# Head 0 stacked by the engines, the units of quads 1 to 3 in the heads' steps, and key heads copied by ScalarE

## The chip, the cores and the metric

The kernel runs as one program on the eight cores of a Trainium2 chip. The cores don't talk to each other: cores 0 to 3 (one die) share one batch element, cores 4 to 7 (the other die) share the other. Each core computes the keys of its whole batch element and takes a quarter of its queries. The metric is the device time in microseconds of the slowest core. A run's time is somewhat longer than the span from the first to the last instruction of that core.

## The reference

A macaron layer in fp32 on x of 2 x 1024 x 128: half a feed-forward part, attention with 16 heads of 64, and the same half feed-forward part again.

```
x = x + 0.5 * ffn(layernorm(x))
x = x + attn(layernorm(x))          # 16 heads of 64, rotary q and k, causal softmax, wq wk wv wo with biases
x = x + 0.5 * ffn(layernorm(x))
ffn:  xr, xk = mixes of x and the token before it
      out = sigmoid(xr @ Wr.T) * (relu(xk @ Wk.T)**2 @ Wv.T)
```

## The kernel before

**Tiling.** Each core has 8 key blocks of 128 tokens and 33 query tokens of each block (32 of its own and one in front, which the second feed-forward part needs): 264 queries. Four heads make a quad. For a quad there are three *units* of work: `UNIT_Q`, the queries (264 columns), and two key units of 512 tokens each. A unit is two projections (even and odd dimensions of four heads, 128 partitions), each of three matmuls, since weights and tokens are held as a rounded head and the rest that rounding leaves (`ws`, `xs`, `xq`). From each projection VectorE makes two products with the rotary tables (`products`, L681). GpSimd adds them in pairs (L441), ScalarE rounds the sums to heads (`round_unit`, L534) and GpSimd subtracts to get the rests (L445). These parts lie in `parts_q` and `parts_k`, whose rows are (head, dimension).

**Stacking.** Attention wants each head's dimensions on 64 or 128 partitions. SyncE's DMA queue moves them: `stack_queries(g)` goes through HBM (`q_scratch`) to `QS` and `QB`, and `stack_keys(h)` makes four DMAs to `KS` (heads of both halves, rests of both halves, L350) and two to `KB` (the heads again, L353). Every DMA of this kind keeps the queue for some 0.6 us. `KS` and `KB` are rings of five heads.

**Loop over heads.** `first_scores(h, part)` (L916, with mask strips L926) puts KS x QS of a head into score banks in three parts. VectorE takes maxima (`maximum`, L710), TensorE transposes them (`transpose_max`, L953), VectorE reduces (L715), TensorE turns them back (`max_rows`, L959), and `shift_rows` (L727) writes the negated maxima into rows of `QB`. `second_scores(h)` (L937) adds KB x QB, whose extra rows subtract the maximum. ScalarE takes the exponentials (L552). `weigh_tokens` (L974) multiplies them with the normalized tokens, ScalarE copies that to `Y` (`copy_weighted`, L559), and `project_out` (L991) multiplies with `VO`, the product of the value and output weights of a head.

**Order.** It is written out by hand for each engine. *Step h* is what TensorE does from `second_scores(h)` to `second_scores(h + 1)`: the second scores of h, the weighing of h - 1 in three parts, `first_scores(h + 1, 2)`, `first_scores(h + 2, 0)`, `transpose_max(h + 1)`, `max_rows(h + 1)`, `first_scores(h + 2, 1)` and `project_out(h - 2)`. Six units (quads 0 and 1) are projected ahead of the loop, which starts with `first_scores(0)`; the six of quads 2 and 3 are in the steps 1, 2, 3, 5, 6 and 7 (`UNIT_AT`). One unit, `QUICK_UNIT`, is added up by VectorE rather than GpSimd (L692, L696). ScalarE's order in step h is: three exponentials of h, `begin_max(h + 2)` (L543), the rounding of the unit of step h - 1 if there is one, `copy_weighted(h - 1)`.

**Ahead of the units.** After the load of x come the first layer norm, its transposes, and the feed-forward part in three groups of tokens; then the second layer norm (`norm_scale` on GpSimd, L386 and L389; `normalize` on VectorE, L601), its transposes (L816) and the split of the tokens into heads and rests (L516, L517, L661, L663). GpSimd's queue has between these: the wait for wv, wo and bv (`value_weights_loaded`), one subtraction over the value weights of all heads (L408), the 32 products of TensorE that make VO (L872), and four weight rests (L416).

Of the kernel before, what the change touches and what calls it, by code (L numbers as in the profile page):

```python
# [21 lines left out]
P = 128  # L22
# [42 lines left out]
AUX = 32  # L65
# [5 lines left out]
UNIT_Q = 0  # L71
FIRST_BANKS = (MAX_BANK, PROJ_BANK, Y_BANK)


FIRST_UNITS = [(g, u) for g in range(2) for u in range(UNITS)]
FIRST_FILLS = 2 * len(FIRST_UNITS)
QUICK_UNIT = (0, 2)

UNIT_AT = {QUAD * g - 7 + u: (g, u) for g in range(2, QUADS) for u in range(UNITS)}
# [19 lines left out]
def unit_no(quad, unit):  # L99
    return UNITS * quad + unit  # L100


def pool_units(quad, unit):

    return unit_no(quad, unit) + 1 - ((quad, unit) > QUICK_UNIT)


def macaron(nc, x_in, halo_in, w_in, b_in, wv_in, wo_in, bv_in, bo_in, rope_k_in, rope_q_in, wr_t, wk_t, wv_t, mu_in,
            mask_in, tiles_in, first_in, out):
    ctx = ExitStack()  # L110
    with ctx:
# [46 lines left out]
        KB = sb("KB", [AUX + DK, K_RING, S], F32R)  # L158
        QS = sb("QS", [P, Q_RING, NQ], F32R)
        QB = sb("QB", [AUX + DK, Q_RING, NQ], F32R)  # L160
# [5 lines left out]
        wvo = parts_k[0:DK, 1, :, :].rearrange("p a n -> p (a n)").rearrange("p (a h e) -> p a h e", a=2, h=H)  # L166
        bv = sb("bv", [DK, H])
# [20 lines left out]
        tables_loaded = sem("tables_loaded")  # L188
        constants_set = sem("constants_set")
        filler_set = sem("filler_set")  # L190
# [36 lines left out]
        quick_sums_ready = sem("quick_sums_ready")  # L227
        quick_rests_ready = sem("quick_rests_ready")
# [3 lines left out]
        kb_loaded = [sem(f"kb_loaded{a}") for a in range(K_RING)]  # L232
# [44 lines left out]
        def unit_parts(quad, unit, part):  # L277
            if unit == UNIT_Q:
                return parts_q[:, part, :]
            return parts_k[:, quad % 2, part, (unit - 1) * CHUNK:unit * CHUNK]  # L280
# [9 lines left out]

        def units_done(quad, unit):
            return 2 * unit_no(quad, unit) + 2
# [4 lines left out]
        def _(sp):  # L297
# [8 lines left out]
            sp.dma_start(b_all[:, :, :], b_in).then_inc(weights_loaded, 16)  # L306
            for n, source in enumerate((wv_in, wo_in)):
                sp.dma_start(wvo[:, n, :, :], source).then_inc(value_weights_loaded, 16)
            sp.dma_start(bv[:, :], bv_in).then_inc(value_weights_loaded, 16)
            sp.dma_start(rope_q[:, :, :], rope_q_in).then_inc(tables_loaded, 16)  # L310
            sp.dma_start(rope_k[:, :, :], rope_k_in).then_inc(tables_loaded, 16)
# [3 lines left out]
            sp.dma_start(bo[:, :], bo_in).then_inc(mask_loaded, 16)  # L315

            def stack_queries(g):

                sp.wait_ge(part_rests_ready, 2 * pool_units(g, UNIT_Q))
                for h in range(QUAD):  # L320
                    rows = slice(HALF * h, HALF * (h + 1))
                    sp.dma_start(q_dram[g, h].rearrange("a p n -> p a n"),
                                 parts_q[rows, :, :]).then_inc(q_stored, 16)
                sp.wait_ge(q_stored, 16 * QUAD * (g + 1))
# [3 lines left out]
                slots = slice(QUAD * (g % 2), QUAD * (g % 2 + 1))  # L328
                heads = q_dram[g, :, 0:2].rearrange("h a p n -> (a p) h n")
                rests = q_dram[g, :, 2:4].rearrange("h a p n -> (a p) h n")  # L330
                sp.dma_start(QS[0:DK, slots, :].bitcast(F32), heads).then_inc(q_loaded[g % 2], 16)
                sp.dma_start(QS[DK:P, slots, :].bitcast(F32), heads).then_inc(q_loaded[g % 2], 16)
                sp.dma_start(QB[AUX:AUX + DK, slots, :].bitcast(F32), rests).then_inc(q_loaded[g % 2], 16)

            def stack_keys(h):
# [3 lines left out]
                if h % QUAD == 0:  # L339
                    sp.wait_ge(part_heads_ready, units_done(g, UNITS - 1))  # L340
# [3 lines left out]
                for a in range(4):  # L344
                    if h == 0 and a == 2:
                        sp.wait_ge(part_rests_ready, 2 * pool_units(0, 1))
                        sp.wait_ge(quick_rests_ready, 2)
                    elif h % QUAD == 0 and a == 2:
                        sp.wait_ge(part_rests_ready, 2 * pool_units(g, UNITS - 1))
                    sp.dma_start(KS[HALF * a:HALF * (a + 1), slot, :].bitcast(F32),  # L350
                                 parts_k[rows, g % 2, a, :]).then_inc(k_loaded[slot], 16)
                for a in range(2):
                    sp.dma_start(KB[AUX + HALF * a:AUX + HALF * (a + 1), slot, :].bitcast(F32),  # L353
                                 parts_k[rows, g % 2, a, :]).then_inc(kb_loaded[slot], 16)

            for g in range(QUADS):
                stack_queries(g)
                for h in range(QUAD * g, QUAD * (g + 1)):
                    stack_keys(h)
                if g == 0:  # L360

                    sp.wait_ge(residual_updated, 3)
                    sp.dma_start(x1_dram[:, 1:PITCH, :].rearrange("s p e -> p s e"),
                                 X[0:PIECE, 0:BLOCKS, :]).then_inc(x1_stored, 16)
                    sp.dma_start(x1_dram[:, 0, :], X[0:BLOCKS, HALO_TILE, :]).then_inc(x1_stored, 16)
                    sp.wait_ge(x1_stored, 32)
                    sp.dma_start(XQ[:, :, :], x1_dram.rearrange("s p e -> (s p) e").rearrange("(t p) e -> p t e", p=QT)
                                 ).then_inc(xq_loaded, 16)
# [783 lines left out]
```

## Time and profile before

| | us |
|---|---|
| median of 3 runs | 185.05 (184.89 to 188.21) |
| the profiled execution: time | 184.38 |
| its span (slowest core, 5) | 182.6 |
| spans of the eight cores | 179.2 to 182.6 |
| TensorE busy, matmul | 147.0 (81%) |
| VectorE busy | 124.5 (68%) |
| ScalarE busy | 61.8 (34%) |
| GpSimd busy | 67.7 (37%) |
| first projection of a unit | 41.75 |
| first scores of head 0 | 60.70 |
| second scores of head 0 | 67.31 |
| second scores of head 15, about | 161.4 |

Times within the execution are microseconds from the first instruction of core 5. A row of a timeline gives its start, its duration (of all merged instructions), engine, line, operation, output and inputs, how many instructions it merges, and in brackets the idle time before it with what ended it. Granted clock 1.00 is TensorE's level of 2.4 GHz and 0.50 that of 1.2 GHz.

### The profile page before, as it was taken

What the parts mean: (1) busy time and instruction counts of PE and PEld (TensorE: products, weight loads), DVE (VectorE), ACT (ScalarE), POOL (GpSimd) and SP (SyncE); (2) the same over time, 40 slices, a digit from 0 to 9 for tenths busy, and PEclk for the clock granted to TensorE, in tenths of its full rate; (3) what the DMA queues carried; (4) which work ended last, traced back from release to release, by engine and by line L of the source; (5) the groups of instructions that cost most, each with busy time, mean ns of one, the idle gap of its engine ahead of it and who ended that gap; (6) DMA issues with size and microseconds to landing.
All of it is one profiled execution on the core that took longest, in us unless ns stands there. A gap on an engine that the chain in (4) does not pass through costs nothing.

```text
span 182.6 us, 3009 instructions; the slowest of 8 cores (179.2 to 182.6 us)
## 1 busy us (share of the span) xinstructions
PE 147.0 (81%) x1000; PEld 127.5 (70%) x1000; DVE 124.5 (68%) x347; ACT 61.8 (34%) x139; POOL 67.7 (37%) x82
## 2 busy tenths in 40 slices
PE   0269976128727678999999999999999999999891
PEld 0144766017516476987999999999999999998561
DVE  1978825676999387477796989896676766744432
ACT  3045315110331345312534533446334233334011
POOL 3630199232966826430749530848300000000100
PEclk9999999655895555599999999999999999999999
DMA  4999920000359995569976699957698700000001
GB/s 129 241 175 230 357 84 7 0 0 0 76 132 248 220 215 126 151 150 247 240 180 178 153 264 221 208 146 178 139 203 180 172 2 4 0 0 4 0 0 30
DMA packets 12834, 24.15 MB, mean 132 GB/s; under 512 B 2728, under 2 KB 8979, under 8 KB 12435
## 3 DMA queue, kind: packets, MB, share of 16 engines
q1 hardware_dynamic: 12819, 23.96, 54.8%
q8 instruction: 8, 0.13, 0.3%
q14 instruction: 7, 0.06, 0.1%
HBM read 8.93 MB, written 2.43 MB: 62 GB/s over the span
## 4 chain that ended last, share of the span: by engine, by line
PE 50%; DMA 14%; SPq 14%; DVE 8%; POOL 6%; issue 4%; ACT 1%; DVEq 0%
PE PS L974 18%; DMA bv<-in_bv 8%; PE PS L991 7%; SPq L350 6%; PE PS L937 6%; PE PS L916 6%; PE PS L902 4%; DMA KS<-parts_k 3%; PE PS L953 3%; SPq L353 3%; DVE rt L681 2%; DMA q_scratch<-parts_q 2%; PE PS L822 2%; POOL parts_k L408 2%; DVE rt L692 2%
## 5 line engine op out<-in xcount | busy, mean ns | idle before, releaser
L974 PE MATMUL PS<-early,XN 128*128 128x264 f32 (+7 forms) x256 | 46.4, 316 | 0.0
L710 DVE TENSOR_TENSOR early<-PS,early 128x231 f32<-128x231 f32 (+6 forms) x112 | 32.8, 293 | 13.3 <-PE PS L926 7.8
L974 PEld LDWEIGHTS PS<-early,XN 128*128 128x128 f32 x256 | 38.0, 193 | 2.0
L441 POOL TENSOR_TENSOR rt<-rt 128x512 f32<-128x512 f32 (+1 forms) x22 | 23.4, 1083 | 21.0 <-DVE rt L681 21.0
L916 PE MATMUL PS<-QS,KS 128*128 128x264 f32 (+7 forms) x128 | 28.7, 330 | 1.1 <-DMA KS<-parts_k 1.1
L552 ACT ACTIVATE early<-PS 128x496 f32<-128x496 f32 (+1 forms) x48 | 21.0, 503 | 16.5 <-PE PS L937 16.5
L916 PEld LDWEIGHTS PS<-QS,KS 128*128 128x128 f32 x128 | 22.1, 215 | 2.3 <-issue 1.4
L681 DVE SCALAR_TENSOR_TENSOR rt<-PS,b_all,rope_k 128x512 f32<-128x512 f32 x32 | 22.2, 743 | 2.0 <-PE PS L902 1.8
L902 PE MATMUL PS<-xs,ws 128*128 128x512 f32 x48 | 17.6, 504 | 5.1 <-DVE rt L681 5.1
L445 POOL TENSOR_TENSOR parts_k<-rt,parts_k 128x512 f32<-128x512 f32 x14 | 18.0, 1306 | 7.7 <-ACT parts_k L534 7.7
L543 ACT ACTIVATE early<-PS 128x264 f32<-128x264 f32 x16 | 6.3, 392 | 39.6 <-PE PS L926 39.6
L937 PE MATMUL PS<-QB,KB 96*128 96x264 f32 (+7 forms) x128 | 18.7, 291 | 0.2 <-DVE QB L727 0.2
L816 PE MATMUL PS<-ident,XN 128*128 128x128 f32 (+2 forms) x18 | 4.5, 382 | 17.5 <-DVE XN L601 17.5
L937 PEld LDWEIGHTS PS<-QB,KB 96*128 96x128 f32 x128 | 17.3, 208 | 0.4 <-issue 0.3
L902 PEld LDWEIGHTS PS<-xs,ws 128*128 128x128 f32 x48 | 10.9, 248 | 7.7 <-DVE rt L681 5.7
L460 POOL TENSOR_TENSOR var_eps<-mv,eps 88x3 f32<-88x3 f32 x1 | 0.2, 188 | 43.1 <-DVE mv L788 43.1
L816 PEld LDWEIGHTS PS<-ident,XN 128*128 128x128 f32 (+2 forms) x18 | 2.9, 194 | 18.4 <-DVE XN L601 12.2
L715 DVE TENSOR_REDUCE neg_max<-PS 88x3 f32<-88x384 f32 x16 | 8.8, 553 | 8.8 <-PE PS L953 8.8
L991 PE MATMUL PS<-VO,Y 128*88 128x130 f32 x96 | 14.0, 282 | 0.8 <-ACT Y L559 0.5
L742 DVE SCALAR_TENSOR_TENSOR XQ<-PS,recip,XQ 88x128 f32<-88x128 f32 x48 | 13.8, 341 | 1.0 <-POOL XQ L456 0.5
L601 DVE TENSOR_SCALAR XN<-X,mv,rstd 128x128 f32<-128x128 f32 (+2 forms) x18 | 9.6, 684 | 7.2 <-POOL rstd L389 6.9
L991 PEld LDWEIGHTS PS<-VO,Y 128*88 128x88 f32 x96 | 10.9, 158 | 1.2 <-issue 0.6
(103 smaller groups left out, 202.5 us busy)
## 6 DMA issues: line engine op xcount, KB each, us to landing
KS<-parts_k SPq DMA_DIRECT2D x64, 128.0 KB, 3.1
KB<-parts_k SPq DMA_DIRECT2D x32, 128.0 KB, 2.8
q_scratch<-parts_q SPq DMA_DIRECT2D x16, 132.0 KB, 2.5
QS<-q_scratch SPq DMA_DIRECT2D x8, 264.0 KB, 4.4
rope_k<-in_rope_k SPq DMA_DIRECT2D x1, 2048.0 KB, 19.5
QB<-q_scratch SPq DMA_DIRECT2D x4, 264.0 KB, 5.0
rt<-in_w SPq DMA_DIRECT2D x1, 1024.0 KB, 6.0
rope_q<-in_rope_q SPq DMA_DIRECT2D x1, 528.0 KB, 15.4
```

What stands on the lines that cost most here:

```text
L350: sp.dma_start(KS[HALF * a:HALF * (a + 1), slot, :].bitcast(F32), parts_k[rows, g % 2, a, :]).then_inc(k_loaded[slot], 16)
L441: pool.tensor_tensor(place[:, 2 * half, :], place[:, 2 * half, :], place[:, 3 - 2 * half, :], ALU.add).then_inc(sums_ready, 1)
L445: pool.tensor_tensor(unit_parts(g, u, 2 + half), place[:, 2 * half, :], unit_parts(g, u, half), ALU.subtract).then_inc(part_rests_ready, 1)
L552: act.activation(PT[:, h % 2, PART_START[part]:PART_START[part] + n], PS[:, bank_of(h, part), 0:n], ACT.Exp).then_inc(exps_ready, 1)
L681: dve.scalar_tensor_tensor(out=rt[:, n % 2, 2 * half + k, cols], in0=PS[:, fill_bank(fill), cols], scalar=b_all[:, g, what:what + 1], in1= ...
L710: dve.tensor_tensor(place, PS[:, bank_of(h, part), start:start + cols_of(b)], place, ALU.max).then_inc(max_steps, 1)
L742: dve.scalar_tensor_tensor(out=XQ[:, t, :], in0=bank[:, t, 0:E], scalar=recip[:, h % 2, t:t + 1], in1=XQ[:, t, :], op0=ALU.mult, op1=ALU.a ...
L902: done = pe.matmul(place, weights[:, a, :], tokens[:, b, :], start=(n == 0), stop=(n == 2))
L916: pe.matmul(bank[:, start:start + cols_of(b) + extra(b)], KS[:, slot, b * P:(b + 1) * P], QS[:, h % Q_RING, b * PITCH - extra(b):], start= ...
L937: done = pe.matmul(bank[:, start:start + cols_of(b) + extra(b)], KB[:, slot, b * P:(b + 1) * P], QB[:, h % Q_RING, b * PITCH - extra(b):], ...
L974: done = pe.matmul(PS[:, Y_BANK, b * PITCH:NQ], XN[:, b, :], PT[:, h % 2, col:col + cols_of(b)], start=(b == 0), stop=(b == PARTS[2][-1][0]))
L991: done = pe.matmul(PS[0:QT, out_bank(h), t * OUT_PITCH:(t + 1) * OUT_PITCH], Y[:, h % 2, t * QT:(t + 1) * QT], VO[:, h, :], start=True, st ...
```

## The change

1. **Order of units.** `SEQUENCE` replaces quad by quad: (0, keys 0), (0, queries), (0, keys 1), (1, queries) are projected ahead of the loop; eight units follow in steps 0, 1, 2, 3, 4, 6, 7 and 8. Quad 1's two key units are in steps 0 and 1, quad 2's units in steps 2, 3, 4 and quad 3's in 6, 7, 8.
2. **Sums on TensorE.** The units (0, queries) and (0, keys 1) get the sums of their products by four fp32 matmuls each with the identity (`begin_sums`, `end_sums`); ScalarE rounds from PSUM and VectorE subtracts from PSUM. The unit (0, keys 0) stays on GpSimd.
3. **Head 0** is written into `KS`, `QS` and `QB` by ScalarE, VectorE and GpSimd (`round_first_keys`, `round_summed`, `split_first_head`, `first_key_rests`), with no DMA. Heads 1 to 3 go by DMA as before.
4. **`KB`.** The two DMAs of a head to `KB` are gone. ScalarE copies 64 x 1024 elements per head from `KS` to `KB` (`copy_key_heads`). The rows of the maxima move behind the 64 rows of keys; the ones of `KB` come by one DMA.
5. **Second layer norm.** The value weights' subtraction is cut in four, placed behind `normalize` of groups 1 and 2 in GpSimd's queue; the weight rests come ahead of it; the value products are made in the gaps of the first units. Loads are reordered, and the rotary table of the keys is loaded in two halves, wo after them. The query tokens' way through HBM moves ahead of the stacking.
6. **ScalarE's order.** In step h: exponentials of h, (steps 1 and 2: rounding of the unit of step h - 1), `begin_max(h + 2)`, (later steps: that rounding), `copy_weighted(h - 1)`, and then `copy_key_heads(h + 1)`, for which `second_scores(h + 1)` waits. The table of the exponential is loaded ahead of `begin_max(0)`.
7. `first_scores(1, 0)` and `(1, 1)` move behind `second_scores(0)`.

No further matmuls stand in front of the projections to fill TensorE's idle time.

```diff
-UNIT_AT = {QUAD * g - 7 + u: (g, u) for g in range(2, QUADS) for u in range(UNITS)}
+SEQUENCE = [(0, 0), (0, UNIT_Q), (0, 2)] + [(g, u) for g in range(1, QUADS) for u in (UNIT_Q, 0, 2)]
+FIRST_UNITS = SEQUENCE[:4]
+SUMMED_UNITS = [(0, UNIT_Q), (0, 2)]
+UNIT_AT = dict(zip((0, 1, 2, 3, 4, 6, 7, 8), SEQUENCE[4:]))
...
 # SyncE, stack_keys
-                for a in range(2):
-                    sp.dma_start(KB[AUX + HALF * a:AUX + HALF * (a + 1), slot, :].bitcast(F32),
-                                 parts_k[rows, g % 2, a, :]).then_inc(kb_loaded[slot], 16)
...
+            keep_queries_tokens()
+            sp.wait_ge(pe_rests_ready, 2)
+            for h in range(1, QUAD):
+                store_query(0, h)
+            sp.wait_ge(q_stored, q_stores(1))
+            load_queries(0, 1)
...
 # ScalarE
+            def round_summed(k):
+                (g, u), cols = SUMMED_UNITS[k], slice(0, unit_cols(SUMMED_UNITS[k][1]))
+                for half in range(2):
+                    act.wait_ge(pe_sums_ready, 2 * k + half + 1)
+                    act.activation(unit_parts(g, u, half).bitcast(F32R), PS[:, SUM_BANKS[k][half], cols],
+                                   ACT.Copy).then_inc(pe_heads_ready, 1)
+                for half in range(2):
+                    rows, heads = slice(HALF * half, HALF * (half + 1)), unit_parts(g, u, half)[0:HALF, :]
+                    act.wait_ge(pe_heads_ready, 2 * k + half + 1)
+                    if u == UNIT_Q:
+                        for place in (QS[rows, 0, :], QS[DK + HALF * half:DK + HALF * (half + 1), 0, :]):
+                            act.activation(place, heads, ACT.Copy).then_inc(first_head_rounded, 1)
                     else:
+                        act.activation(KS[rows, 0, CHUNK:S], heads, ACT.Copy).then_inc(first_head_rounded, 1)
+
+            def copy_key_heads(h):
+                if h == 0:
+                    act.wait_ge(first_head_rounded, 8)
+                else:
+                    act.wait_ge(k_loaded[h % K_RING], k_loads(h))
+                if h >= K_RING:
+                    act.wait_ge(shifted, score_no(h - K_RING, 3))
+                act.activation(KB[0:DK, h % K_RING, :], KS[0:DK, h % K_RING, :], ACT.Copy).then_inc(kb_copied, 1)
...
+            copy_vo(0)
+            round_unit(0, 0)
+            round_summed(0)
+            copy_vo(1)
+            round_first_keys()
+            act.wait_ge(part_rests_ready, 2)
+            act.wait_ge(first_head_rounded, 6)
+            round_summed(1)
+            copy_key_heads(0)
+            act.activation(warm[:, :], eps[0:1, 0:1], ACT.Exp)
             begin_max(0)
+            copy_vo(2)
+            copy_vo(3)
             for h in range(H):
                 exponentials(h)
+                if h == 0:
+                    begin_max(1)
+                    copy_key_heads(1)
+                if h in (1, 2):
+                    round_unit(*UNIT_AT[h - 1])
                 if h + 2 < H:
                     begin_max(h + 2)
                 if h == 0:
                     round_unit(*FIRST_UNITS[-1])
-                if h - 1 in UNIT_AT:
+                if h > 2 and h - 1 in UNIT_AT:
                     round_unit(*UNIT_AT[h - 1])
                 if h:
                     copy_weighted(h - 1)
+                    if h + 1 < H:
+                        copy_key_heads(h + 1)
...
 # VectorE
+            split_tokens(0)
+            split_tokens(1)
+            normalize(1, 2, *group(1, 2), X, XN)
+            products(0, 0, 0)
+            split_tokens(2)
+            products(0, 0, 1)
+            products(0, UNIT_Q, 0)
+            products(0, UNIT_Q, 1)
+            products(0, 2, 0)
+            split_summed(0)
+            products(0, 2, 1)
+            split_first_head(0)
+            split_first_head(1)
+            split_summed(1)
...
 # TensorE, second_scores
-                pe.wait_ge(kb_loaded[slot], 16 * 2 * (h // K_RING + 1))
+                if h == 0:
+                    pe.wait_ge(ones_loaded, 16)
+                pe.wait_ge(kb_copied, h + 1)
...
+            transpose_group(1, 0)
+            transpose_group(1, 1)
+            project(0, 0, 0)
+            transpose_group(1, 2)
+            project(0, 0, 1)
+            project(0, UNIT_Q, 0)
+            project(0, UNIT_Q, 1)
+            value_products(0)
+            project(0, 2, 0)
+            begin_sums(0)
+            end_sums(0)
+            value_products(1)
+            project(0, 2, 1)
+            begin_sums(1)
+            end_sums(1)
+            for half in range(2):
+                project(*FIRST_UNITS[-1], half)
             pe.wait_ge(mask_ready, 2)
+            pe.wait_ge(pe_rests_ready, 2)
             for part in range(3):
                 first_scores(0, part)
+            value_products(2)
+            value_products(3)
             transpose_max(0)
-            first_scores(1, 0)
             max_rows(0)
-            first_scores(1, 1)
             for h in range(H):
                 second_scores(h)
+                if h == 0:
+                    pe.wait_ge(vo_ready, QUADS)
+                    first_scores(1, 0)
+                    first_scores(1, 1)
```

## Rows read from the trace of the kernel before

**Rows 1.** Page, 40 slices: TensorE's granted clock in tenths.
```profile
PEclk9999999655895555599999999999999999999999
```

**Rows 2.** Chain that ended last, in order: start, duration, what.
```profile
6.97 15.16 DMA bv<-in_bv
22.46 3.61 POOL parts_k L408
...
81.50 5.09 DMA KS<-parts_k
```

**Rows 3.** Timeline, 11 to 43 us: second layer norm and first projection.
```profile
11.08 0.47 DVE L618 TENSOR_SCALAR ffn_w<-ffn_w,mu 128x128 f32<-128x128 f32 x2
...
28.55 1.01 POOL L389 TENSOR_TENSOR rstd<-var_eps,neg_half 128x4 f32<-128x4 f32 x1
...
29.59 3.01 DVE L601 TENSOR_SCALAR XN<-X,mv,rstd 128x128 f32<-128x128 f32 x4 [0.93 <-POOL rstd L389]
...
41.75 1.66 PE L902 MATMUL PS<-xq,ws 128*128 128x264 f32 x6 [1.90 <-issue]
```

**Rows 4.** Timeline, 20 to 48 us: fp32 matmuls; projections at the low clock.
```profile
20.42 1.02 PE L832 MATMUL PS<-early,ffn_w 128*128 128x512 f32 x2
...
43.21 4.84 PE L902 MATMUL PS<-xs,ws 128*128 128x512 f32 x12
```

**Rows 5.** Page, costliest groups: a product of 512 columns on VectorE.
```profile
L681 DVE SCALAR_TENSOR_TENSOR rt<-PS,b_all,rope_k 128x512 f32<-128x512 f32 x32 | 22.2, 743 | 2.0 <-PE PS L902 1.8
```

**Rows 6.** Timeline, 60 to 82 us: head 0, then the second scores of head 2.
```profile
60.70 0.75 PE L916 MATMUL PS<-QS,KS 128*128 128x264 f32 x2 [0.73 <-DMA KS<-parts_k]
...
66.36 1.28 ACT L552 ACT_TABLE_LOAD   x1
...
67.31 1.89 PE L937 MATMUL PS<-QB,KB 96*128 96x264 f32 x8
...
81.62 1.07 PE L937 MATMUL PS<-QB,KB 96*128 96x264 f32 x8 [0.20 <-DVE QB L727]
```

**Rows 7.** Busy time of 1 us stretches, core 5: granted clock, DMA share, GB/s last.
```profile
47.00:48.00 1.00, 1.00 (x5) 0.82 (x4) 0.86 (x2) 0.00 (x0) 1.00 (x2) 0.83 0.00 0
...
54.00:55.00 1.00, 0.00 (x0) 0.00 (x0) 0.90 (x3) 0.17 (x1) 0.00 (x0) 0.58 1.08 275
```

**Rows 8.** Timeline, 115 to 129 us: step 7 has a key unit, step 8 none.
```profile
115.42 1.07 PE L937 MATMUL PS<-QB,KB 96*128 96x264 f32 x8
...
120.71 1.15 ACT L534 ACTIVATE parts_k<-rt 128x512 fp32r<-128x512 f32 x2
121.77 0.37 ACT L559 ACTIVATE Y<-PS 128x264 f32<-128x264 f32 x1
...
122.48 1.07 PE L937 MATMUL PS<-QB,KB 96*128 96x264 f32 x8
...
128.12 1.07 PE L937 MATMUL PS<-QB,KB 96*128 96x264 f32 x8
```

**Rows 9.** Timeline, 137 to 140 us: the end of a step without a unit.
```profile
138.31 0.39 ACT L559 ACTIVATE Y<-PS 128x264 f32<-128x264 f32 x1 [0.58 <-PE PS L974]
...
139.42 1.07 PE L937 MATMUL PS<-QB,KB 96*128 96x264 f32 x8
```

**Rows 10.** Groups by form, ScalarE: copies from SBUF of 512 and 264 columns.
```profile
L534 ACT ACTIVATE parts_k<-rt 128x512 fp32r<-128x512 f32 x16 | 9.5, 627 | 5.9 <-POOL rt L441 3.7 <-DVE rt L692 2.2
...
L534 ACT ACTIVATE parts_q<-rt 128x264 fp32r<-128x264 f32 x8 | 3.2, 421 | 8.6 <-POOL rt L441 8.6
```

**Rows 11.** Timelines of ScalarE, GpSimd and SyncE's queue, 126 to 131 us: head 12's keys.
```profile
126.33 1.14 ACT L534 ACTIVATE parts_k<-rt 128x512 fp32r<-128x512 f32 x2
127.03 2.51 POOL L445 TENSOR_TENSOR parts_k<-rt,parts_k 128x512 f32<-128x512 f32 x2 [0.64 <-ACT parts_k L534]
127.49 3.20 SPq L350 DMA_DIRECT2D KS<-parts_k  x4
```

**Rows 12.** Page, DMA issues: one KS DMA, median from issue to landing last.
```profile
KS<-parts_k SPq DMA_DIRECT2D x64, 128.0 KB, 3.1
```

More of the change, by code:

```diff
@@ L99, in unit_no @@
 def unit_no(quad, unit):
-    return UNITS * quad + unit
+    return SEQUENCE.index((quad, unit))
 def pool_units(quad, unit):
-    return unit_no(quad, unit) + 1 - ((quad, unit) > QUICK_UNIT)
+    return sum(1 for x in SEQUENCE[:unit_no(quad, unit) + 1] if x not in SUMMED_UNITS)
 def macaron(nc, x_in, halo_in, w_in, b_in, wv_in, wo_in, bv_in, bo_in, rope_k_in, rope_q_in, wr_t, wk_t, wv_t, mu_in,
@@ L655, in _, with split_tokens @@
             update_residual(2)
-            normalize(1, 2, *group(1, 2), X, XN)
-            for g in range(3):
+            def split_tokens(g):
                 n = BLOCKS if g == 0 else CHUNK
@@ L743, in add_output @@
                                              in1=XQ[:, t, :], op0=ALU.mult, op1=ALU.add).then_inc(outputs_added, 1)
-            dve.wait_ge(tables_loaded, 32)
-            dve.wait_ge(weight_rests_ready, QUADS)
-            for unit in FIRST_UNITS[:-1]:
-                for half in range(2):
-                    products(*unit, half)
-                if unit == QUICK_UNIT:
-                    rotate_quickly()
             dve.wait_ge(mask_loaded, 64)
@@ L993, in project_out, with value_products @@
                 done.then_inc(outputs_ready, 1)
-            for unit in FIRST_UNITS:
-                for half in range(2):
-                    project(*unit, half)
+            def value_products(g):
+                if g == 0:
+                    pe.wait_ge(value_weights_ready, 2 + QUADS)
+                    pe.wait_ge(output_weights_loaded, 16)
+                    pe.wait_ge(query_rests_ready, 3)
+                elif g > 1:
+                    pe.wait_ge(pe_rests_ready, g + 1)
+                for k in range(QUAD):
+                    h = QUAD * g + k
+                    done = pe.matmul(PS[:, VO_BANKS[g], k * E:(k + 1) * E], wv[:, h, :], wo[:, h, :],
+                                     start=True, stop=True)
+                done.then_inc(vo_summed, 1)
@@ new lines, in _ @@
+            transpose_group(1, 0)
[13 more added lines that the diff above has]
+            end_sums(1)
+            for half in range(2):
+                project(*FIRST_UNITS[-1], half)
```

353 lines of the change are left out of this document (210 added, 143 removed).

## The prediction

> **What bounds the kernel now.** I read the chain of waits first, then the granted clock, then the timeline around each stage. Until the loop over heads settles, the chain does not run through TensorE's arithmetic. It waits 15 us for the load of bv, then 3.6 us for GpSimd's subtraction over all value weights [rows 2]; GpSimd's rstd for the second layer norm comes only after these, at 28.55, and VectorE needs 3.01 us for four tiles, while GpSimd is busy beside it, against 0.24 us a tile where GpSimd was idle [rows 3]. So the first projection starts at 41.75. Head 0's scores wait for DMAs until 60.70 and its second scores run at 67.31 [rows 6]. The last such wait is head 4's keys: the DMA at 81.50 lands at 86.59 [rows 2], and the first scores of head 4, in step 2, follow at once. TensorE runs at 1.2 GHz for most of 32 to 78 us [rows 1]; it rose at 47.3, after a dense stretch of projections, and fell at 54.2, after a stretch with next to no matmuls [rows 7]. From head 4 on TensorE is busy without a gap: a step lasts 5.64 us without a unit of its own (122.48 to 128.12) and 7.05 with a key unit (115.42 to 122.48) [rows 8]. What is bought there in TensorE's queue is paid in full.
>
> I split the change at one point, head 4's first scores in step 2: ahead of it everything that the stacking and the layer norm give, behind it the steady loop.
>
> **Part 1, up to head 4's first scores.**
> - *Second layer norm.* bv and the value subtraction leave GpSimd's way. The weight rests stand ahead of it instead (four of about 1.25 us); ScalarE rounds the weights only behind the second relu of the keys, from 17.2, so they end near 22.8. VectorE's statistics of group 1 end at 23.4, rstd near 25.0 (a rstd lasts 1.01 [rows 3]) instead of 29.56. The tiles go at some 0.3 us, as the value subtractions wait for them. Group 2's statistics end near 28.9, the first token rests near 29.9: the first projection starts near 29.9, 11.9 us earlier.
> - *Units ahead of the loop.* At the low clock three matmuls of 512 columns take 1.21 us (4.84 for twelve) and an fp32 matmul of 512 columns 1.02 at the high one, about 2 at the low one [rows 4]; a product is 0.74 [rows 5]. Chained: rstd of group 2 at 30.15, its tiles normalized by 31.5; two products to 33.0, the split of group 2 to 34.5, two products to 36.0, the queries' four (0.42 each) to 37.7. TensorE meanwhile transposes group 2, projects (0, keys 0) and the queries to 36.1, makes the value products of quad 0 (1.7) and projects the first half of (0, keys 1) by 39.1. TensorE is dense from 34.5, so I take the clock to rise near 40, as it did at 47.3. The identity sums then are 1.9 us for the queries (four of 264) and 3.5 for the keys (four of 512); at the low clock they would be 5.3 us more, the upper bound. ScalarE's six small copies delay `copy_vo(1)` to 43.8, for which the second sums wait. Sums end at 47.3, roundings and copies at 49.0: first scores of head 0 near 49.1, 11.6 earlier.
> - *Head 0.* ScalarE does `copy_key_heads(0)` (1.05, below), the table load (1.28 [rows 6]) and its dummy ahead of `begin_max(0)`, which so starts at 51.4 and not at 49.9. Before, the table load lay in a wait. From `begin_max(0)` to the second scores 5.7 us passed before (61.6 to 67.3); at the high clock it is 4.7 (copy 0.4, maxima 2.4, transposes 0.5, reduction, rows and shift 1.3). Second scores at 56.1: 11.2 earlier. The row of the table load shows no drain around it. The Trainium skill (ScalarE: Activation LUTs, "What ACT_TABLE_LOAD costs") puts a switch of sets at about 2.66 us with its drain; by that figure the head would be 1.4 us later, and an estimate of the whole with it 1.4 longer.
> - *Steps 0 and 1.* Step 0 now has, on VectorE, the products of (1, queries) and of a key unit (1.8 and 2.8) beside head 1's and 2's maxima, and `begin_max(1)` comes only behind ScalarE's exponentials: 9.6 us, VectorE the bound, against 5.9. Step 1 is 7.7. Second scores of head 2 at 73.4 instead of 81.62 [rows 6]: the lead has shrunk to 8.2.
> - *Keys of quad 1.* The products of (1, keys 1) end at 71.0; GpSimd sums until 73.6 (two in 2.5, as its subtractions [rows 11]). ScalarE rounds them behind the exponentials of head 2, 75.1 to 76.3; GpSimd's rests end at 78.3, the last of four KS DMAs is issued at 78.9 and lands at 81.4 (2.5; the median is 3.1 [rows 12]). TensorE gets there at 77.8 and waits 3.6 us. First scores of head 4 at 81.4 instead of 86.6: **-5.2**. SyncE's queue is no longer the limit: 16 DMAs fewer for heads 1 to 4, at 0.6 each, cost nothing and give nothing, since the unit is late.
> - *The clock.* Between first scores and second scores of head 0, after `value_products`, TensorE has 0.8 us of work in 3.2, and in step 0 again 0.7 in 4 while it waits for the maxima of head 1. That is like the stretch ahead of 54.2, where it fell, though less empty [rows 7]. If it falls near 56 and comes back in step 1, steps 0 and 1 grow by about 1.6 and 2.9, and head 4's first scores come at up to 85.5; with no fall at 81.4. I take half: **+2.3**. The Trainium skill (TensorE: Matmul & The Clock Gate, "HAM oscillation — how this bites in real kernels") says that waits between bursts of matmuls throttle the clock and that each burst then starts slow. By that rule it would also fall in the 3.6 us wait of step 2; that is the rival below.
>
> **Part 2, from there on.**
> - *The copy to KB.* ScalarE's copies take 627 ns for 512 columns and 421 for 264 [rows 10], 0.83 ns a column, so 1.05 us for 1024. It stands behind `copy_weighted`. In a step without a unit Y starts 1.11 us before the next second scores [rows 9]. With it: 0.29 until the next instruction may start (consecutive ones overlap by 0.1), 1.05, 0.07 for the signal, 1.41. TensorE, which had no gap, waits **0.30 us** in each of the steps 2 to 14: 13 x 0.30 = **+3.9**. Bounds: nothing if the copy takes under 0.75; 0.5 us a step (6.5) if it doesn't overlap and reads as slowly as it writes. I take the row that is the same kind of copy.
> - *Rounding ahead of it.* Where a key unit is rounded in the same step, Y itself is late: it starts at 121.77, 0.71 before the second scores [rows 8]. So the copy costs 0.70 there. Steps 4, 5, 8 and 9: 4 x 0.40 = **+1.6**. The queries' roundings fit. Queued behind the waiting copy on ScalarE are only the exponentials of h + 1, which wait for the second scores in any case.
> - *One more key unit behind the point.* Before, (2, keys 1) and the three units of quad 3 were left to project; now (2, keys 0) is left too. The row of the two steps gives the price: 7.05 - 5.65 = **+1.4**.
> - *Keys of quads 2 and 3.* Their last unit is in step 4 and 8, a step later, and head 8's and 12's first scores in steps 6 and 10 as before. Now: rounding until 5.0 us into the next step, rests until 7.1, last DMA issued at 7.7 (127.49 + 3.20 less its own 0.6, against a step begun at 122.48 [rows 8, 11]), landed at 10.6 with 3.1 [rows 12]. TensorE arrives at 6.35 + 3.7 = 10.05 for head 8 and at 6.35 + 3.0 = 9.3 for head 12: stalls of 0.6 and 1.3, **+1.9**. Bounds 0.5 (DMAs of 2.3) and 4.
> - The KB DMAs gone, fewer rows in the second scores, the tail from head 15 on: nothing, TensorE's second scores stream the same columns.
>
> **Sum.** -5.2 + 2.3 + 3.9 + 1.6 + 1.4 + 1.9 = +5.9 us on the profiled execution's 184.38 (span 182.6 and 1.8 around it): 190.3. That execution lies 0.7 under the median of the runs, 185.05; I don't add it. **Forecast 190.3**, its own range 188.75 to 193.
>
> **Rivals.**
> 1. *The clock stays up through steps 0 to 2.* No 2.3: 188.0, within 2%. For it: 0.4 to 0.7 us waits in steps 2 and 3 before did not bring it down. Against: the two thin stretches above.
> 2. *Every gap costs.* The clock falls in head 0 and again in the wait for head 4, and is low for 3 to 6 us of step 2 and 3, which costs half of that, 1.5 to 3 us; and if head 0's sums run low, up to 5.3 more. 193 to 197, middle 194. For it: the slow stretch of 54 to 78, in which even nearly full stretches didn't bring it back.
> 3. *Not slower: ScalarE's copy is hidden.* Place: ahead of `second_scores(h + 1)`. If it takes under 0.75 us, the loop keeps its 5.65 and the 5.5 us of copies and roundings fall away. With the clock up: 184.4 - 5.2 + 1.4 + 1.9 = 182.5; with the stacking 1 to 3 us better than my chain, 180 to 181. Against: the linear cost of ScalarE's copies in all rows.
> 4. *The change doesn't do what it says*: head 4's keys come no earlier than now, since the unit moved into step 1. Then the front gives nothing and the sum is rival 2's.
>
> **Numbers.** Forecast 0.35, rival 1 0.25, rivals 2 and 4 together 0.20, rival 3 0.20. A measurement of this kernel tells about 2% from no change, 181.35 to 188.75. Faster: a little over half of rival 3, 0.11. Same: the rest of it (0.09), two thirds of rival 1 (0.17), the lower edge of the forecast (0.05): 0.31. Slower 0.58. The range takes in rival 1, most of rival 2 and the upper end of rival 3: 183 to 195.5.
>
> **What would show it.** First projection at 30, first scores at 49, second scores of head 0 at 56, of head 2 at 73 (later with a low clock), first scores of head 4 at 81 to 85, behind a wait for a KS DMA. In the steady loop the wait of the second scores, ended by ScalarE's copy, of 0.3 us, steps of 5.95, and steps with a rounding of 6.35. A copy of 1.05 us. What would make it wrong: copies under 0.75 us; a first projection after 34; head 4's keys without a wait in front of them; a clock that never rises before step 1.

## The result, and the profile after

The changed kernel is slower: 196.4 us (two runs, 196.38 and 196.97), 1.065 of the kernel before (95% interval 1.058 to 1.071). Here and below, runs in a slower state, in which one die mostly shows a lower granted clock (three of this kernel, 203.3 to 205.8), are left out of times and ratios. The forecast was slower, 190.3, with a range up to 195.5. The direction was right, the size was not, and the time lies outside the range.

The page of the changed kernel, slowest core (7): span, TensorE's granted clock in 40 slices of 4.9 us, and the copies to KB.

```profile
span 194.6 us, 3056 instructions; the slowest of 8 cores (189.1 to 194.6 us)
PEclk9999996589955858975799999999999999999999
L621 ACT ACTIVATE KB<-KS 64x1024 fp32r<-64x1024 f32 x16 | 16.7, 1046 | 0.0
```

[rows 1] has a low stretch ahead of the projections and a long one from 54 to 78 us. Now there are three: ahead of the first sums, around head 0 (with a short rise in it), and from the wait in step 2 on. A copy takes 1.046 us.

The timeline of TensorE, the rows that answer to [rows 3], [rows 6] and the end of [rows 2]: first projection, first scores of head 0, second scores of heads 0, 1 and 2, first scores of head 4, second scores of heads 3 and 4.

```profile
28.81 0.93 PE L1022 MATMUL PS<-xs,ws 128*128 128x512 f32 x3 [2.62 <-DVE xs L765]
...
50.02 0.46 PE L1040 MATMUL PS<-QS,KS 128*128 128x264 f32 x2 [1.28 <-ACT KS L610]
...
57.72 1.89 PE L1063 MATMUL PS<-QB,KB 67*128 67x264 f32 x8 [0.61 <-DVE QB L856]
...
67.61 1.59 PE L1063 MATMUL PS<-QB,KB 67*128 67x264 f32 x8 [0.21 <-DVE QB L856]
...
78.16 1.09 PE L1063 MATMUL PS<-QB,KB 67*128 67x264 f32 x8 [0.76 <-ACT KB L621]
...
86.02 0.78 PE L1040 MATMUL PS<-QS,KS 128*128 128x264 f32 x2 [3.88 <-DMA KS<-parts_k]
...
90.71 1.91 PE L1063 MATMUL PS<-QB,KB 67*128 67x264 f32 x8
...
100.19 1.09 PE L1063 MATMUL PS<-QB,KB 67*128 67x264 f32 x8
```

The layer norm and the stacking of head 0 did what they were counted for: the first projection is 12.9 us earlier, the first scores 10.7, the second scores of head 0 9.6. By head 4 next to nothing of it is left: its first scores start at 86.02, after 3.88 us of waiting for keys, against 86.63. The matmuls behind that wait are slower: the eight second scores of head 3 take 1.91 us, not 1.09. The kernel before has no such wait; its first scores of head 4 and second scores of heads 3 and 4 (core 5):

```profile
86.63 0.49 PE L916 MATMUL PS<-QS,KS 128*128 128x264 f32 x2 [0.39 <-DMA KS<-parts_k]
89.31 1.07 PE L937 MATMUL PS<-QB,KB 96*128 96x264 f32 x8
96.35 1.07 PE L937 MATMUL PS<-QB,KB 96*128 96x264 f32 x8
```

The windows of 1 us of the same core (busy time of TensorE's matmuls first, then the other engines, then granted clock, DMA share, GB/s) show both falls.

```profile
53.00:54.00 1.00, 0.39 (x4) 0.20 (x2) 0.86 (x3) 0.74 (x2) 0.00 (x0) 1.00 0.90 201
54.00:55.00 1.00, 0.00 (x0) 0.00 (x0) 0.80 (x4) 0.03 (x1) 0.00 (x0) 0.66 0.95 205
...
84.00:85.00 1.00, 0.00 (x0) 0.00 (x0) 0.00 (x0) 0.00 (x0) 0.46 (x1) 1.00 0.80 180
85.00:86.00 1.00, 0.00 (x0) 0.00 (x0) 0.00 (x0) 0.00 (x0) 0.00 (x0) 0.52 0.92 205
...
95.00:96.00 1.00, 1.00 (x8) 0.94 (x8) 0.66 (x2) 0.00 (x0) 0.00 (x0) 0.86 0.03 8
```

The clock falls in the wait between first and second scores of head 0 and again in the wait for head 4's keys, and this low stretch ends at 95.3. All eight cores show both falls, at somewhat different times.

In the steady loop the copy ends each step's wait. Step 10, with the wait for head 12's keys in it, and then a plain step:

```profile
142.20 1.09 PE L1063 MATMUL PS<-QB,KB 67*128 67x264 f32 x8 [0.36 <-ACT KB L621]
...
146.96 0.50 PE L1040 MATMUL PS<-QS,KS 128*128 128x264 f32 x2 [1.50 <-DMA KS<-parts_k]
...
149.92 1.09 PE L1063 MATMUL PS<-QB,KB 67*128 67x264 f32 x8
155.86 1.09 PE L1063 MATMUL PS<-QB,KB 67*128 67x264 f32 x8
```

### The profile page after: what moved, and what is told of

The parts are those of the page before. It is cut to its first block, busy times and chain, and to the rows that moved or that the text cites. A ratio compares the mean times of both kernels' runs of the same rounds, so it can differ in the third digit from the quotient of the medians.

```text
span 194.6 us, 3056 instructions; the slowest of 8 cores (189.1 to 194.6 us)
## 1 busy us (share of the span) xinstructions
PE 160.8 (83%) x1016; PEld 134.5 (69%) x1016; DVE 116.2 (60%) x350; ACT 80.1 (41%) x164; POOL 66.3 (34%) x83
## 4 chain that ended last, share of the span: by engine, by line
PE 62%; DVE 10%; ACT 10%; DMA 5%; POOL 5%; issue 5%; SPq 1%; ACTq 0%; DVEq 0%; POOLq 0%
PE PS L1100 17%; PE PS L1063 9%; PE PS L1022 7%; PE PS L1040 5%; PE PS L1118 5%; ACT KB L621 3%; DMA KS<-parts_k 3%; POOL parts_k L507 3%; PE PS L1079 2%; DMA X<-in_x 2%; POOL rstd L438 2%; DVE early L841 2%; PE PS L1143 2%; PE PS L944 2%; ACT parts_k L587 2%
## 5 line engine op out<-in xcount | busy, mean ns | idle before, releaser
L1100 PE MATMUL PS<-early,XN 128*128 128x264 f32 (+7 forms) x256 | 47.9, 323 | 0.0
L1100 PEld LDWEIGHTS PS<-early,XN 128*128 128x128 f32 x256 | 39.9, 200 | 2.6
L642 ACT ACTIVATE early<-PS 128x496 f32<-128x496 f32 (+1 forms) x48 | 21.2, 503 | 15.6 <-PE PS L1063 15.6
L495 POOL TENSOR_TENSOR rt<-rt 128x512 f32<-128x512 f32 (+1 forms) x18 | 19.3, 1095 | 24.2 <-DVE rt L792 24.2
L792 DVE SCALAR_TENSOR_TENSOR rt<-PS,b_all,rope_k 128x512 f32<-128x512 f32 x28 | 19.7, 745 | 10.4 <-PE PS L1022 10.3
L1063 PE MATMUL PS<-QB,KB 67*128 67x264 f32 (+7 forms) x128 | 19.6, 299 | 3.7 <-ACT KB L621 2.6
L1063 PEld LDWEIGHTS PS<-QB,KB 67*128 67x128 f32 x128 | 17.8, 213 | 6.7 <-ACT KB L621 5.6
L1022 PE MATMUL PS<-xs,ws 128*128 128x512 f32 x48 | 19.9, 534 | 2.6 <-DVE xs L765 2.6
L507 POOL TENSOR_TENSOR parts_k<-rt,parts_k 128x512 f32<-128x512 f32 x12 | 15.0, 1273 | 12.6 <-ACT parts_k L587 12.6
L846 DVE TENSOR_REDUCE neg_max<-PS 88x3 f32<-88x384 f32 x16 | 8.8, 552 | 14.4 <-PE PS L1079 14.3
L621 ACT ACTIVATE KB<-KS 64x1024 fp32r<-64x1024 f32 x16 | 16.7, 1046 | 0.0
L1118 PE MATMUL PS<-VO,Y 128*88 128x130 f32 x96 | 14.7, 292 | 0.8 <-ACT Y L649 0.5
L1118 PEld LDWEIGHTS PS<-VO,Y 128*88 128x88 f32 x96 | 11.5, 164 | 1.2 <-issue 0.6
L507 POOL TENSOR_TENSOR parts_q<-rt,parts_q 128x264 f32<-128x264 f32 x6 | 4.3, 744 | 23.1 <-ACT parts_q L587 23.1
```

Source lines behind the costliest of these rows:

```text
L495: pool.tensor_tensor(place[:, 2 * half, :], place[:, 2 * half, :], place[:, 3 - 2 * half, :], ALU.add).then_inc(sums_ready, 1)
L507: pool.tensor_tensor(unit_parts(g, u, 2 + half), place[:, 2 * half, :], unit_parts(g, u, half), ALU.subtract).then_inc(part_rests_ready, 1)
L621: act.activation(KB[0:DK, h % K_RING, :], KS[0:DK, h % K_RING, :], ACT.Copy).then_inc(kb_copied, 1)
L642: act.activation(PT[:, h % 2, PART_START[part]:PART_START[part] + n], PS[:, bank_of(h, part), 0:n], ACT.Exp).then_inc(exps_ready, 1)
L792: dve.scalar_tensor_tensor(out=products_place(n)[:, 2 * half + k, cols], in0=PS[:, fill_bank(fill), cols], scalar=b_all[:, g, what:what + ...
L1022: done = pe.matmul(place, weights[:, a, :], tokens[:, b, :], start=(k == 0), stop=(k == 2))
```

## The experiments

Ratios are to the kernel before, run beside each experiment. "At best" is a kernel's fastest run, and a gain in us is the difference between the fastest runs of two kernels; the changed kernel's is 196.4. By the ratios, gains against it come out 0.8 to 1.4 us smaller. If differences under 2% count as none, the kernels of experiments 1, 2, 4 and 5 are slower than the kernel before, those of 10 and 11 the same, that of 9 faster, and those of 3, 6, 7 and 8 unclear, as their intervals reach across the 2%. "Head 4" below means its first scores in step 2.

**1. The copy to KB earlier in ScalarE's queue.**

```diff
                 if h in (1, 2):
                     round_unit(*UNIT_AT[h - 1])
+                if h and h + 1 < H:
+                    copy_key_heads(h + 1)
                 if h + 2 < H:
                     begin_max(h + 2)
...
                     copy_weighted(h - 1)
-                    if h + 1 < H:
-                        copy_key_heads(h + 1)
```

> The changed kernel with one edit: in steps 1 to 14 ScalarE copies the next head's key heads to KB right behind the exponentials, ahead of begin_max, and not as the last item of the step. The work is the same, only its place in the queue. Theory (the copy costs because it is the last thing the second scores wait for): the steady steps of heads 12 to 14 go from 5.95 to 5.65 us, steps with a key rounding lose 0.6 to 0.7, the whole 5 to 5.5 us: about 191 for the changed kernel's 196.4, provided that the keys' stall of head 12 doesn't grow by as much; it may take back up to 1.5, since the steps get shorter and the keys don't come earlier. Rival (16.7 us more of ScalarE's time are what costs, wherever they stand): no change, 196. The front up to head 4's first scores (86.0) stays within 0.7.

Measured: 1.048 (1.039 to 1.057), fastest run 192.0. The work is the same, so its place costs. Plain steps took 5.65 us. The gain was 4.3 us (3.0 by the ratios) rather than the 5 to 5.5 expected. The shorter steps ran into head 12's keys: on core 7 the stretch from the second scores of head 4 to those of head 15 took 72.65 us, only 0.65 less than in the changed kernel. The core 7 rows of TensorE's timeline, and its clock just behind:

```profile
143.00 0.50 PE L1040 MATMUL PS<-QS,KS 128*128 128x264 f32 x2 [1.75 <-DMA KS<-parts_k]
146.25 1.91 PE L1063 MATMUL PS<-QB,KB 67*128 67x264 f32 x8
...
145.00:146.00 1.00, 1.00 (x9) 1.00 (x8) 0.92 (x3) 0.00 (x0) 0.00 (x0) 0.54 1.01 234
```

Step 10 grew to 8.24 us, and on this core the clock fell at 145.1, so that step 11 took 8.38 with no wait of its own for keys. Four of the eight cores show that third fall.

**2. Filling matmuls in the wait of step 2.**

```diff
+                if h == 2:
+                    pe.wait_ge(exps_ready, score_no(4, 0) - SCORE_BANKS + 1)
+                    pe.wait_ge(filler_set, 1)
+                    keep_busy(17, bank_of(4, 0))
                 if h + 2 < H:
                     first_scores(h + 2, 0)
```

> The changed kernel with 17 filling matmuls of 512 bf16 columns (3.7 us at the high clock) into a free score bank in step 2, ahead of head 4's first scores, where TensorE stands idle for 3.9 us. Theory (the clock falls in that wait and the rest of step 2 and step 3 run at 1.2 GHz): the granted clock stays 1.00 from 75 to the end, first scores of head 4 stay at 86.0, second scores of head 3 at 89.1 (was 90.7), of head 4 at 96.5 to 96.8 (was 100.2): 3.5 us less, about 193. Rival (the slow step 3 is queueing behind the late keys, in VectorE and GpSimd): the clock stays up but second scores of head 4 stay near 100, 196.

Measured: 1.050 (1.044 to 1.055), about 3 us less. TensorE's timeline of core 0: the fills, head 4, second scores of heads 3 and 4.

```profile
76.93 3.83 PE L944 MATMUL PS<-filler 128*128 128x512 bf16 x17
81.01 0.50 PE L1040 MATMUL PS<-QS,KS 128*128 128x264 f32 x2 [0.25 <-DMA KS<-parts_k]
83.96 1.09 PE L1063 MATMUL PS<-QB,KB 67*128 67x264 f32 x8
...
91.30 1.09 PE L1063 MATMUL PS<-QB,KB 67*128 67x264 f32 x8
```

From head 4 to the second scores of head 3 it takes 2.95 us instead of 4.69, and step 3 takes 7.34 instead of 9.48; the slowest core, 4, has the same 2.95 and 7.34. 7.34 is the 7.04 of before and 0.30 for the copy. So the second fall cost 3.9 us of this stretch, and queueing behind the late keys nothing. On core 4 the clock fell again at head 12's keys, and step 11 took 8.55 us instead of 5.94; this takes some of the gain back.

**3. Fills around head 0 as well.**

```diff
             value_products(3)
+            pe.wait_ge(products_ready, 2 * 6)
+            pe.wait_ge(filler_set, 1)
+            keep_busy(8, MAX_BANK)
             transpose_max(0)
+            pe.wait_ge(vo_ready, 3)
+            keep_busy(3, VO_BANKS[2])
             max_rows(0)
+            keep_busy(2, VO_BANKS[2])
...
+                if h == 0:
+                    pe.wait_ge(exps_ready, 3)
+                    keep_busy(7, bank_of(2, 1))    # and 5 behind transpose_max(1)
                 if h + 1 < H:
                     transpose_max(h + 1)
```

> As before, and also filling matmuls around head 0: 8, 3 and 2 between first and second scores of head 0, and 7 and 5 in step 0 around the transposes of head 1's maxima. Theory (both falls of the clock cost): no low clock after 41, second scores of head 0 at 57.0, of head 1 at 66.8, of head 2 at 75, first scores of head 4 at 82 to 83 instead of 86.0, the whole 3.5 (step 2) and 3 to 4 more below the changed kernel: 189.5. Rival (VectorE's and the keys' chain set these steps at either clock): head 4's keys still at 85 to 86, no more than the run with step 2 filled.

Measured: 1.024 (1.019 to 1.028), 188.1 at best: 8 us less than the changed kernel. Step 0 took 8.99 us (9.89 without), step 1 7.30 (10.55), and head 4 came at 83.3 (86.0). The clock was not up throughout: seven of the eight cores still showed a dip of some 3 us between 72 and 79 us, and those seven took 25.2 to 25.4 us from the second scores of head 0 to head 4, the eighth 24.2; core 7 of the changed kernel took 28.3. Both falls cost. What is left of step 0, 9.0 us, is not the clock's.

**4. Quad 3's units one step earlier.**

```diff
-UNIT_AT = dict(zip((0, 1, 2, 3, 4, 6, 7, 8), SEQUENCE[4:]))
+UNIT_AT = dict(zip((0, 1, 2, 3, 4, 5, 6, 7), SEQUENCE[4:]))
```

> The changed kernel with quad 3's units in steps 5, 6, 7 instead of 6, 7, 8. Theory (head 12's first scores wait in step 10 for keys whose last unit was in step 8, 1.8 us): that wait vanishes and everything else stays: 1.8 less, about 194.6. Rival (the stall only moves: ScalarE and GpSimd can't take a unit in every step from 0 to 7): a new wait of VectorE's products for the rests of the unit two before, or head 8's keys later, and no gain.

Measured: 1.060 (1.055 to 1.064), 1 to 2 us less. Head 12's wait is gone (step 10 5.95 instead of 7.72) and no new one came; a unit in each of the steps 0 to 7 is not too much for GpSimd. From the second scores of head 4 to those of head 15 core 7 took 71.5 us instead of 73.3, the 1.8 expected. On the slowest core the clock was low until 97.7 and step 3 took 10.9 us, against 9.5 on core 7 of either kernel; that hides part of the gain.

**5. KB by DMA again.** The two `dma_start` of each head from 1 on are back behind the four to `KS`, and `copy_key_heads` is left for head 0 alone.

> The changed kernel with the two DMAs of each head to KB back (heads 1 to 15) and ScalarE's copies of these heads gone. Theory (the copies cost 0.3 us in a plain step and 0.65 in one with a key rounding, by their place): steps of heads 12 to 14 go to 5.65, 5 us less in the loop; on the other side heads 1 to 3 now take 18 DMAs of SyncE's queue ahead of quad 1 and not 12, 3.7 us more at 0.6 each, and the keys of quads 2 and 3 land later under more traffic, so that part of it comes back: 192 to 194 in all. Rival (the DMAs were what held the old kernel back, and the copies are the cheaper way): 197 or more.

Measured: 1.046 (1.033 to 1.060), 191.6 at best. Plain steps 5.65 us, head 12's wait as long as before (step 10 7.71), and head 4 at 85.58: the 18 DMAs of heads 1 to 3 did not delay it, as SyncE's queue was empty from 73.0 until it began on quad 1's keys at 80.6. The DMAs were not what held the old kernel back in the loop, and ScalarE's copy in its first place cost more than they did.

**6. Early copies and early units.**

> The changed kernel with the copies to KB right behind the exponentials and quad 3's units in steps 5, 6, 7, no fills. Theory: the copies' 5.3 us and head 12's stall of 1.8 both go, and with it the fall of the clock that the longer stall brought in the run with early copies alone (steps 10 and 11 took 8.2 and 8.4 us there): 189.5 against the changed kernel's 196.4. Rival (a unit in every step from 0 to 7 is more than GpSimd and ScalarE can take; the wait moves to head 8's keys): 192 as with the early copies alone.

Measured: 1.027 (1.018 to 1.035), 188.6 at best. Every step from 8 to 13 takes 5.65 us. The low clock of steps 0 to 3 is unchanged.

**7. All three: early copies, early units, fills.**

> The changed kernel with all three: copies behind the exponentials, quad 3's units in steps 5 to 7, fills around head 0 and ahead of head 4's first scores. Theory (the three costs are separate and add up: copies 5.3, clock 7.5 to 8, head 12 1 to 1.8): 196.4 less 14 = 182, one per cent under the kernel before. Rival (they overlap; what is left is the keys of quad 1, a wait of 3 to 5 us in step 2): 185 to 186, no better than before.

Measured: 0.984 (0.975 to 0.993), 180.7 at best: 1.6% under the kernel before, less than the 2% that would count as faster. The clock of the slowest core's page, and TensorE's rows around step 2:

```profile
PEclk9999996558999999999999999999999999999998
...
74.29 1.06 PE L1063 MATMUL PS<-QB,KB 67*128 67x264 f32 x8 [0.21 <-DVE QB L856]
78.10 3.83 PE L944 MATMUL PS<-filler 128*128 128x512 bf16 x17
82.57 0.49 PE L1040 MATMUL PS<-QS,KS 128*128 128x264 f32 x2 [0.64 <-DMA KS<-parts_k]
85.24 1.07 PE L1063 MATMUL PS<-QB,KB 67*128 67x264 f32 x8
```

The wait for head 4's keys is as long as ever, now some 4.5 us, filled. Alone the three gave 4.3, 8.3 (fills) and 2.1 us, 14.7 in all (11.5 by the ratios); together they give 15.6 (14.8). That it is more fits experiment 6, where early copies and early units gave 7.8 together (7.0 by the ratios; 3.9 as the sum of the two alone), since the shorter steps no longer run into head 12's keys.

**8. The kernel before, with fills where it was idle**: 20 ahead of (1, keys 0), 8 and 2 around head 0's transposes, 4 in step 0.

> The kernel before with filling matmuls where TensorE stands idle: 20 ahead of the first half of the unit (1, keys 0), 8 and 2 around head 0's transposes, 4 in step 0. Theory (its low clock from 54 to 78 us cost it too): the clock stays up from 47 on, steps 0 and 1 take 5 and 6.5 us instead of 5.9 and 8.4, but head 4's keys, which come from SyncE's queue at 86, hold step 2, so only 0 to 1 us are gained, 183.5 to 184.5. Rival (the clock is worth as much there as in the changed kernel): 3 to 5 us less, 180 to 181.

Measured: 1.023 (1.013 to 1.034), no gain; both expectations missed. The rows of its slowest core (1), TensorE's timeline and then the windows around the wait:

```profile
78.71 1.06 PE L937 MATMUL PS<-QB,KB 96*128 96x264 f32 x8 [0.20 <-DVE QB L727]
...
86.41 0.78 PE L916 MATMUL PS<-QS,KS 128*128 128x264 f32 x2 [3.08 <-DMA KS<-parts_k]
...
91.10 1.90 PE L937 MATMUL PS<-QB,KB 96*128 96x264 f32 x8
100.72 1.07 PE L937 MATMUL PS<-QB,KB 96*128 96x264 f32 x8
...
85.00:86.00 1.00, 0.00 (x0) 0.00 (x0) 0.00 (x0) 0.00 (x0) 0.00 (x0) 1.00 1.00 242
86.00:87.00 1.00, 0.59 (x3) 0.51 (x3) 0.00 (x0) 0.00 (x0) 0.00 (x0) 0.66 1.07 250
```

Second scores of head 2 came 2.9 us earlier than in [rows 6], head 4's keys at nearly the same time (86.41, 86.63). TensorE now waits 3.08 us there, where the wait was 0.39 before, and the clock falls; step 3 took 9.62 us instead of 7.04. The eight cores divide by that wait. On six it lasts 2.73 to 4.15 us, the clock falls, and from head 4 to the second scores of head 4 they take 12.2 to 14.4 us. On cores 0 and 5 it is at most 1.29 us, the clock stays up, and that stretch takes 9.73 us, as before. So on the six the old kernel's slow front had been filling the wait for its keys. The fills did not hold the clock up throughout either: every core shows a dip somewhere between 59 and 77 us. This is the changed kernel's story in small.

**9. The rounding of (1, keys 1) ahead of head 2's exponentials**, on top of the combination.

```diff
+                if h == 2:
+                    round_unit(*UNIT_AT[1])
                 exponentials(h)
```

> The combination of early copies, quad 3's units in steps 5 to 7 and both fills, and with it ScalarE rounds the unit (1, keys 1) ahead of the exponentials of head 2 and not behind them. Theory (what is left in step 2 is the chain of quad 1's last keys: sums, rounding, rests, DMAs): the rests start 1.5 to 2.5 us earlier, first scores of head 4 come at 80 to 81 instead of 82.6, the whole 1.5 to 2.5 less, 178 to 179. Rival (the DMAs queue behind heads 1 to 3 and the queries in SyncE's queue, so that the rounding doesn't matter): 82.6 and 180.5 stay.

Measured: 0.974 (0.969 to 0.980), 179.3 at best, the fastest version. The rests start at once behind the sums and head 4 comes at 80.96. ScalarE, GpSimd and TensorE:

```profile
74.52 2.51 POOL L507 TENSOR_TENSOR parts_k<-rt,parts_k 128x512 f32<-128x512 f32 x2
74.59 0.63 ACT L587 ACTIVATE parts_k<-rt 128x512 fp32r<-128x512 f32 x1 [0.60 <-POOL rt L495]
80.96 0.58 PE L1042 MATMUL PS<-QS,KS 128*128 128x264 f32 x2
```

The rests had started 2.39 us after the second scores of head 2 in the combination (76.68 against 74.29) and now 1.10 after (74.52 against 73.42), and step 2 is 0.65 shorter (10.30 against 10.95 on the slowest cores). The fastest run is 1.4 us below the combination's (1.8 by the ratios). Only the 0.65 of it is traced to the edit, less than expected; what is left of the wait is the rests' 2.5 us and the DMAs.

**10. The combination with the late copies.**

> The combination with the copies to KB back at the end of the step, as in the changed kernel. It prices the place of the copy with the clock up throughout. Theory: 0.30 us a plain step and 0.65 where a key unit is rounded, 5 to 5.5 us in all: 185.5 to 186. Rival (part of the copies' 5 us was cover for late keys, as the run with early copies alone lost some of it again): 183.

Measured: 1.016 (1.012 to 1.020), 186.9 at best. Against the combination that is 6.1 us, 5.9 by the ratios, a little more than expected. Steps 11 to 13 took 5.94 or 5.95 instead of 5.65, steps with a key rounding 0.6 to 0.65 more. Step 2 took 11.98 us on the slowest core, 3, where the clock dipped from 74 to 78 us. On the five cores whose clock held from 46 us on (0, 2, 4, 5 and 6) it took 10.84 to 10.86, no more than the 10.56 to 11.31 of the combination (on core 1, without a dip in it, 11.72, as its keys landed 0.9 us later behind their rests). Core 5, second scores of head 2, fills, head 4, second scores of head 3:

```profile
72.79 1.09 PE L1063 MATMUL PS<-QB,KB 67*128 67x264 f32 x8 [0.76 <-ACT KB L621]
76.63 3.83 PE L944 MATMUL PS<-filler 128*128 128x512 bf16 x17
80.68 0.50 PE L1040 MATMUL PS<-QS,KS 128*128 128x264 f32 x2 [0.22 <-DMA KS<-parts_k]
83.63 1.09 PE L1063 MATMUL PS<-QB,KB 67*128 67x264 f32 x8
```

From the second scores of head 0 to those of head 15 the five cores took 105.9 us and those of the combination 99.9 to 100.8. So with the clock up the copies' place costs 5.1 to 6.0 us, and none of that in step 2, where the copy fits into the wait for the keys. The rival's 183 did not come.

**11. The combination with late units.**

> The combination with quad 3's units back in steps 6, 7 and 8. Theory (head 12's keys come too late for shorter steps): steps of heads 10 and 11 wait 2 to 2.6 us in first scores of head 12, and on cores where the clock falls in that wait 2.5 more: 183 to 185.5. Rival (the units' place is worth only the 1.8 us of the stall in the changed kernel): 182.

Measured: 0.993 (0.990 to 0.996), 182.1 at best. Step 10 took 7.06 instead of 5.65, and the clock fell behind this shorter wait (1.10 to 1.15 us) on no core. The rival was nearer.

## Why the prediction was wrong

**What held.** The stages up to head 0 came within 1.6 us: first projection 28.8 (29.9 forecast), first scores 50.0 (49.1), second scores of head 0 57.7 (56.1). The copy is 1.046 us (1.05), a plain step 5.94 (5.95), a step with a key rounding 6.28 (6.35), and the queries' rounding fits. Head 12 waits 1.8 us for its keys (1.3), head 8 hardly (0.05 against 0.6). From the second scores of head 4 to those of head 15 the kernel before took 65.2 us (96.35 to 161.53), the changed one 73.3 (100.19 to 173.49): 8.1 more. Of the forecast's 8.8 for Part 2, the copies of these steps, the roundings, the extra unit and the two stalls make 8.2.

The 1.4 us that the Trainium skill's drain on the table load (ScalarE: Activation LUTs, "What ACT_TABLE_LOAD costs") would have added ahead of head 0 did not come. ScalarE's rows show the copy, the load, the dummy and `begin_max(0)` with no gap between them:

```profile
49.84 1.06 ACT L621 ACTIVATE KB<-KS 64x1024 fp32r<-64x1024 f32 x1
50.92 1.28 ACT L660 ACT_TABLE_LOAD   x1
52.22 0.20 ACT L660 ACTIVATE warm<-eps 1x1 f32<-1x1 f32 x1
52.33 0.36 ACT L633 ACTIVATE early<-PS 128x264 f32<-128x264 f32 x1
```

**Wrong: the term of the clock.** The forecast gave the first fall half its price (+2.3) and the second none: the second was in rival 2, to which I gave 0.20 together with the fourth. Both falls happened on all eight cores. The runs with fills show what each cost:

- *Up to the second scores of head 0.* From the first scores it took 7.70 us, and 7.29 with fills (experiments 3 and 10): 0.4 for the clock.
- *From there to head 4.* 28.3 us on core 7; 24.2 on the five cores of experiment 10 whose clock held and on the one such core of experiment 3: 4.1 for the clock. GpSimd's rests end 3.0 us before head 4 in both (83.07 and 86.02; 77.71 and 80.68 on core 5 of experiment 10). The forecast had 25.3 without a fall. The second scores of head 2, forecast for 73.4, came at 78.16.
- *From head 4 to the second scores of head 4.* 4.69 + 9.48 us, against 2.95 + 7.34 with the wait filled (experiment 2): 3.9 for the clock, against nothing in the forecast. Rival 2 had put 1.5 to 3 on it.

Together the clock cost 8.4 us where the sum had 2.3. The missing 6.1 are all of 196.4 - 190.3, so the errors of the other terms cancel, which is luck in part: head 0's first scores were 0.9 late and the way on to the second scores 0.3, but the way to head 4 was 1.1 shorter than forecast, apart from the clock.

The error of reasoning was at one place. I computed the 3.6 us wait in step 2 (3.88 came), and in the rival I wrote what it would do, but priced the forecast as if a wait were only as long as it lasts. The rule of the Trainium skill that I had cited, that a wait between bursts makes the next burst start slow (TensorE: Matmul & The Clock Gate, "HAM oscillation — how this bites in real kernels"), is what the rows of 84 to 96 us show. The row of 54 to 55 us in [rows 7], a fall behind a wait, had shown it too.

**What the change is worth, part by part.** Its front is sound: with the copy elsewhere in the queue, the last units one step earlier and its two waits filled, it takes 1.6% less than the kernel before, and 2.6% less with one rounding moved; only the second is beyond 2%. Its copy in that place costs 5 to 6 us, its waits some 8 through the clock, the late units 1 to 2. Not settled: why head 0's first scores were 0.9 us late, and why the fills left a dip of the clock at 72 to 79 us on seven cores in experiment 3, on two in experiment 10 and on none in the combination.

## What to carry to other kernels

A stage made faster ahead of a fixed arrival only lengthens the wait for it, and where that wait is TensorE's it can be paid twice, as idle time and as half-speed matmuls behind it (here 3.88 us and 3.9 more): find what is late next, and fill the wait or price the fall. Work that nobody needs yet goes into an idle slot of its engine's queue, never behind the last thing that ends a step: a copy of 1.05 us on an engine that had been 34% busy cost 0.3 to 0.65 us in each of 13 steps.

## What the runs showed of the hardware

TensorE's granted clock fell in or behind the wait for head 4's keys on every core where it was unfilled and lasted 2.7 to 4.2 us (the changed kernel and experiments 1, 4, 5, 6 and 8). Around shorter waits it went either way. At head 12's keys in experiment 1 it fell on the four cores that waited 1.73 to 1.94 us, and not on the four that waited 1.25 to 1.78. It fell on core 4 of experiment 2, which waited 1.30 us, and on none of experiment 11 (1.10 to 1.15). Around head 0 it fell at 54.3 on core 7, 0.9 us after the last matmul of the value products, in a wait of 1.90 us. So the length of the wait alone does not tell whether it falls.

It was low from 85.0 to 95.3 us on core 7 of the changed kernel, although TensorE's record shows matmuls one behind the other from 86.0 on, and until 96.7 on core 4. Filling with all-zero bf16 matmuls of 512 columns (17 in 3.83 us) held the clock through the wait for head 4's keys on all cores of experiments 2, 3, 7, 9, 10 and 11.

A table load on ScalarE took 1.28 us, with 0.02 us on either side of it.
